# New order in the preparation and in tile 0's post stage, the normalisation of half the tiles on GpSimd, and clock products moved to where attention has ended

**Trace summary.** How to read it: one execution, slowest core, us unless ns; L and a number is a source line. 1 busy time by engine, 2 the same in 40 slices (tenths; PEclk the granted TensorE clock), 3 DMA queues, 4 the chain that set the end, 5 groups by cost and what they waited for, 6 DMA issues and landing times.

```text
span 1284.0 us, 76830 instructions
## 1 busy us (share of the span) xinstructions
PE 1131.6 (88%) x35075; PEld 740.3 (58%) x35075; DVE 616.2 (48%) x2423; ACT 663.2 (52%) x2211; POOL 403.2 (31%) x1104
## 2 busy tenths in 40 slices
PE   6788788999999999999999999999999998977787
PEld 3455555666666666666656565656565656544333
DVE  4787324454545454545454444445454535343332
ACT  2688655555555555555555555555454545422211
POOL 4632143333232324242424242323232323122200
PEclk9899688999999999999999999999999999966999
DMA  7200000000000000000000000000000000000000
GB/s 186 83 1 3 6 3 11 5 17 5 10 11 10 11 10 11 10 11 10 11 10 11 8 13 7 15 7 14 5 17 5 16 5 17 4 8 9 5 9 6
DMA packets 16185, 19.77 MB, mean 15 GB/s; under 512 B 3570, under 2 KB 14962, under 8 KB 15860
## 3 DMA queue, kind: packets, MB, share of 16 engines
q1 hardware_dynamic: 13824, 12.59, 3.5%
q10 hardware_dynamic: 2036, 2.27, 0.7%
HBM read 10.66 MB, written 2.10 MB: 10 GB/s over the span
## 4 chain that ended last, share of the span: by engine, by line
PE 59%; DVE 18%; ACT 12%; issue 7%; POOL 2%; DVEq 0%; POOLq 0%; ACTq 0%
PE bank L1542 32%; DVE bank L1223 13%; ACT hist L871 9%; PE bank L1423 6%; PE bank L1454 6%; PE bank L1472 6%; PE bank L1294 2%; PE bank L1300 1%; PE bank L1558 1%; PE bank L1531 1%; PE bank L1325 1%; ACT qT L782 1%; PE bank L1306 1%; DVE work L1168 0%; POOL nq L427 0%
## 5 line engine op out<-in xcount | busy, mean ns | idle before, releaser
L1223 DVE STREAM_TRANSPOSE bank<-bank 128x64 f32<-128x64 f32 x1024 | 271.4, 265 | 563.9 <-PE bank L1542 559.9
L1542 PE MATMUL bank<-wh,hist 128*16 128x64 f32 x16384 | 441.1, 225 | 90.3 <-ACT hist L871 62.3
L871 ACT ACTIVATE hist<-bank 128x4 f32<-128x4 f32 x1024 | 178.3, 174 | 534.8 <-DVE bank L1223 533.7
L1542 PEld LDWEIGHTS bank<-wh,hist 128*16 128x16 f32 x16384 | 258.9, 97 | 325.9 <-ACT hist L871 299.1
L1472 PE MATMUL bank<-qT,kT 96*128 96x64 bf16 x3840 | 200.5, 196 | 14.8 <-ACT spare_buf L794 4.3
L794 ACT ACTIVATE xp_buf<-bank 128x512 f32<-128x512 f32 x320 | 189.3, 593 | 4.8 <-PE bank L1472 4.7
L1472 PEld LDWEIGHTS bank<-qT,kT 96*128 96x128 bf16 x3840 | 142.6, 99 | 76.5 <-ACT xp_buf L794 17.1
L1423 PE MATMUL bank<-wf,work 128*32 128x256 f32 x2048 | 161.6, 385 | 0.5 <-issue 0.5
L1454 PE MATMUL bank<-xp_buf,vals 128*17 128x64 f32 x5120 | 143.3, 222 | 2.7 <-issue 2.6
L427 POOL TENSOR_TENSOR scal<-scal,halves 128x1 f32<-128x1 f32 (+2 forms) x180 | 106.0, 589 | 100.9 <-ACT work L815 45.3
L1306 PE MATMUL bank<-ident_bf 128*128 128x128 bf16 (+3 forms) x543 | 126.8, 258 | 0.0
(11 more groups left out here) (227 smaller groups left out, 1306.3 us busy)
## 6 DMA issues: line engine op xcount, KB each, us to landing
wf<-in_L_cond_w_f_dram SPq DMA_DIRECT2D x2, 1024.0 KB, 6.2
work<-in_x_dram SPq DMA_DIRECT2D x32, 64.0 KB, 2.2
work<-work SPq DMA_DIRECT2D x16, 128.0 KB, 2.1
out_dram<-work SPq DMA_DIRECT2D x64, 32.0 KB, 1.6
xp_buf<-in_x_dram SPq DMA_DIRECT2D x2, 768.0 KB, 17.6
wf<-in_L_cond_w_ada_dram ACTq DMA_DIRECT2D x2, 512.0 KB
xp_buf<-in_x_dram SPq DMA_DIRECT2D x2, 256.0 KB, 4.1
wf<-in_L_cond_w_ada_dram ACTq DMA_DIRECT2D x2, 256.0 KB
```

What stands on the lines that cost most here:

```text
L871: a.activation(hist[:, :, ROWS * (t + 1):ROWS * (t + 1) + B], z[:, 64:128].rearrange("p (c r) -> p c r", c=2)[:, :, B * m:B * m + B], ACT. ...
L1223: v.transpose(z[:, 64:128], z[:, 0:64]).then_inc(s["tr_v"], 1)
L1542: mm = t_.matmul(z[32 * j:32 * j + ROWS, 0:64], hist[:, c, base:base + ROWS], wh[:, c, 64 * j:64 * j + 64], start=False, stop=(c == 1 and ...
```

**Timings so far.**

| what | value |
|---|---|
| time, median of 3 | 1280.72 us |
| the profiled execution: time, span | 1285.81 us, 1284.0 us |
| busy: TensorE, its weight loads | 1131.6 us (88%), 740.3 us (58%) |
| busy: ScalarE, VectorE, GpSimd | 663.2 us, 616.2 us, 403.2 us |
| mean granted TensorE clock | 0.959 of full speed |
| chain that ended last | TensorE 59%, VectorE 18%, ScalarE 12%, issue 7%, GpSimd 2% |

**Reference program.**

```python
# layer 0: attention and a feed-forward block, in hyperbolic form, modulated by cond
ada = cond[:, None, :] @ w_ada + b_ada
sh_msa, sc_msa, g_msa, sh_mlp, sc_mlp, g_mlp = jnp.split(ada, 6, axis=-1)
xm = expmap0(layer_norm(logmap0(x)) * (1 + sc_msa) + sh_msa)
q, k, v = (_to_heads(plin(xm, w, b)) for w, b in ((w_q, b_q), (w_k, b_k), (w_v, b_v)))   # 16 heads of 16
attn = softmax(logmap0(q) @ logmap0(k).T / 4)
out_h = expmap0(attn @ logmap0(v))
x1 = mobius_add(x, expmap0(g_msa * logmap0(plin(_from_heads(out_h), w_o, b_o))))
xm = expmap0(layer_norm(logmap0(x1)) * (1 + sc_mlp) + sh_mlp)
ff = plin(plin(xm, w_f1, b_f1), w_f2, b_f2)
x = x + mobius_add(x1, expmap0(g_mlp * logmap0(ff)))
# layer 1: a recurrence over all 1024 tokens, one after the other
for t in range(1024):
    h = tanh(x[:, t] @ Wx + b + h @ Wh)
    out[:, t] = x[:, t] + h
```

**Modification.** It has four parts. (1) Clock products: FILL_1 is empty; two products of 384 columns stand in the slots after (n, t) = (13, 42), except in those with matmuls of the post stage. (2) The preparation has a new order: first statistics over 6 tiles instead of 4, the modulation in two halves, tile 0's query and its attention chunks in other pairs, the steps of one pair in a new order on each engine, w_ada's second load on another queue. The inverse root by Newton steps (11 instructions) has one step of third order and 9 instructions. (3) The normalisation of pairs 4 to 7 runs on GpSimd instead of ScalarE. (4) Tile 1's attention has tables of its own, and queries of tiles 1 and 2 stand in other slots.

```diff
-CHUNKS = {2: (0,), 3: (1,), 4: (2, 3), 5: (4,), 6: (5,), 7: (6,)}
-FIRST = 4
+CHUNKS = {2: (0,), 3: (1,), 4: (2,), 5: (3,), 6: (4, 5), 7: (6,)}
+FIRST = 6
...
-    if n + 3 >= 2 and live(n + 3):
+    if n + 3 >= 3 and live(n + 3):
         query(n + 3, t + LEAD)
-    if t >= TOK - LEAD + Q1[0] and live(n + 3):
+    if n == -2 and t >= TOK - LEAD:
+        for at in FIRST_QUERY.get(t + LEAD - TOK, ()):
+            query(2, at)
+        for at in STACK_1.get(t + LEAD - TOK, ()):
+            att(1, at)
+    if n == -1:
+        for at in STACK_2.get(t + LEAD, ()):
+            att(2, at)
+    if t >= TOK - LEAD + (Q1[0], UNIT_AT[0], 0)[max(0, -n)] and live(n + 3):
         att(n + 3, t + LEAD - TOK)
...
-FILL_1 = (2, 3, 5, 6, 12, 13, 15, 16, 18, 19, 20, 22, 23, 26, 27, 36, 46, 47, 48, 51, 52, 53, 54, 55, 58, 59, 63)
+FILL_1 = ()
+TAIL = 42
+HEAVY = {Z_TURN, T2_TURN, *WO, *F1, *Y1_TURN, *F2, *O_TURN}
+FIRST_UNIT_AT = (4, 4, 4, 4, 5, 8, 12, 12, 18, 18, 18, 21, 21, 21, 21, 22, 22, 22, 24, 24, 24, 27, 29, 31, 32, 32, 32,
+                 32, 36, 37, 38, 40)
...
+FIRST_QUERY = {0: (*Q_PE, Q_BIAS), 1: (Q_SQUARE,), 2: (Q_SUM,), 3: (Q_FACTOR,), 9: Q_SCALE}
+STACK_1 = {0: (QT[0],), 1: (QT[1],), 4: (QE[1], QE_V[1])}
+STACK_2 = {14: (Q1[0],), 15: (Q1[1],), 16: (QR,), 17: (Q2,), 18: (Q3,), 58: (QT[0],), 60: (QE[0], QE[1])}
...
 def spare(n, t):
...
     if n + (t >= TOK - LEAD) >= TILES - 1:
         return [3, 3]
+    if n + (t >= TAIL) >= TILES - 2:
+        return [] if t + LEAD in HEAVY else [3, 3]
     return [2] if t in FILL_2 else [1] if t in FILL_1 else []
...
+            def normal(m, e):          # on GpSimd, for pairs 4 to 7
+
+                i = 2 * m + e
+                pool.wait_ge(s["t1_pe"], i - 1)
+                g.tensor_scalar(xn[:, e, :], x_all[:, i, :], alpha_all[:, i:i + 1], beta_all[:, i:i + 1],
+                                ALU.mult, ALU.add).then_inc(s["xn_g"], 1)
...
-                for _ in range(3):
-                    link(v.scalar_tensor_tensor(t_, y_, -0.5, y_, ALU.mult, ALU.mult))
-                    link(v.tensor_tensor(t_, t_, x_, ALU.mult))
-                    link(v.scalar_tensor_tensor(y_, t_, 1.5, y_, ALU.add, ALU.mult))
+                link(v.scalar_tensor_tensor(t_, y_, -FIRST_A, y_, ALU.mult, ALU.mult))
+                link(v.tensor_tensor(t_, t_, x_, ALU.mult))
+                link(v.scalar_tensor_tensor(y_, t_, FIRST_B, y_, ALU.add, ALU.mult))
+                link(v.scalar_tensor_tensor(t_, y_, CUBIC, y_, ALU.mult, ALU.mult))
+                link(v.tensor_tensor(t_, t_, x_, ALU.mult))
+                link(v.scalar_tensor_tensor(t_, t_, -1.25 / CUBIC, t_, ALU.add, ALU.mult))
+                link(v.scalar_tensor_tensor(y_, t_, 1.875, y_, ALU.add, ALU.mult))
...
             def prepare(m, left):      # TensorE
-                if m:
+                if m > 1:
                     for half in range(2):
                         stacks(m - 1, 1, half)
-                if left:
+                if m and left:
                     norms(m + 1)
                     for e in range(2):
                         project(m + 1, e)
                 ks = [(kc, u) for kc in CHUNKS.get(m, ()) for u in range(4)]
+                if m == 2:
+                    for at in QT:
+                        att(0, at)
                 for k in ks[0:2]:
-                    first_scores(*k)
+                    if m > 2:
+                        first_scores(*k)
+                if m == 0:
+                    modulation(0)
                 for half in range(2):
                     stacks(m, 0, half)
-                    if left == 2:
+                    if m > 1 and left == 2:
                         turns(m + 2, half)
```

More of the change, by code:

```diff
@@ L169, with by_slot @@
       47, 48, 49, 52, 52, 52, 53)
-FILL_1 = (2, 3, 5, 6, 12, 13, 15, 16, 18, 19, 20, 22, 23, 26, 27, 36, 46, 47, 48, 51, 52, 53, 54, 55, 58, 59, 63)
+FILL_1 = ()
 FILL_2 = ()
 EARLY_FILL = (25,)
-SCORE_UNITS = {at: [u for u, x in enumerate(UNIT_AT) if x == at] for at in UNIT_AT}
-EXPS = {at: [u for u, x in enumerate(EXP_AT) if x == at] for at in EXP_AT}
-OUTPUT_CHUNKS = {at: [k for k, x in enumerate(CHUNK_AT) if x == at] for at in CHUNK_AT}
+TAIL = 42
+HEAVY = {Z_TURN, T2_TURN, *WO, *F1, *Y1_TURN, *F2, *O_TURN}
+FIRST_UNIT_AT = (4, 4, 4, 4, 5, 8, 12, 12, 18, 18, 18, 21, 21, 21, 21, 22, 22, 22, 24, 24, 24, 27, 29, 31, 32, 32, 32,
+                 32, 36, 37, 38, 40)
+FIRST_EXP_AT = (10, 10, 10, 10, 10, 10, 12, 18, 20, 22, 22, 22, 24, 24, 24, 28, 28, 28, 28, 28, 29, 29, 29, 34, 34,
+                35, 35, 35, 37, 37, 37, 43)
+FIRST_CHUNK_AT = (10, 14, 15, 15, 15, 15, 16, 16, 16, 16, 16, 16, 16, 17, 21, 21, 22, 22, 22, 24, 24, 24, 24, 24, 24,
+                  24, 24, 24, 31, 31, 31, 31, 31, 31, 31, 32, 32, 32, 33, 33, 35, 35, 37, 37, 37, 37, 37, 37, 38, 38,
+                  38, 38, 38, 38, 38, 40, 45, 46, 48, 48, 49, 57, 57, 57)
+FIRST_QUERY = {0: (*Q_PE, Q_BIAS), 1: (Q_SQUARE,), 2: (Q_SUM,), 3: (Q_FACTOR,), 9: Q_SCALE}
+STACK_1 = {0: (QT[0],), 1: (QT[1],), 4: (QE[1], QE_V[1])}
+STACK_2 = {14: (Q1[0],), 15: (Q1[1],), 16: (QR,), 17: (Q2,), 18: (Q3,), 58: (QT[0],), 60: (QE[0], QE[1])}
+def by_slot(table):
+    return {at: [k for k, x in enumerate(table) if x == at] for at in table}
+SCORE_UNITS, FIRST_UNITS = by_slot(UNIT_AT), by_slot(FIRST_UNIT_AT)
+EXPS, FIRST_EXPS = by_slot(EXP_AT), by_slot(FIRST_EXP_AT)
+OUTPUT_CHUNKS, FIRST_CHUNKS = by_slot(CHUNK_AT), by_slot(FIRST_CHUNK_AT)
 def spare(n, t):
@@ L202 @@
 LOG_STEP = 0.5 * math.log(2.0) * 2.0 ** -23
-MAGIC = float(0x5F3759DF)
+MAGIC = float(0x5F1FFFF9)
+FIRST_A, FIRST_B = 0.703952253, 0.703952253 * 2.38924456
+CUBIC = math.sqrt(0.375)
 def build(nc, x, cond, w_q, b_q, w_k, b_k, w_v, b_v, w_o, b_o, w_f1, b_f1, w_f2, b_f2, w_ada, b_ada,
@@ L276, in build @@
         y = tuple(buf.rearrange("p (e n) -> p e n", e=2) for buf in (y0, y1st))
-        bns = y[0][:, 0, 0:6 * TILES].rearrange("p (i n) -> p i n", n=6)
+        bns = y[1][:, 0, 0:6 * TILES].rearrange("p (i n) -> p i n", n=6)
         hist_flat = hist[:].rearrange("p c n -> p (c n)")
@@ L366, in _ @@
             sp.dma_start(wq[:], w_q.rearrange("(c p) n -> p c n", p=P)).then_inc(s["wq_in"], 16)
+            for c in range(DC):
+                sp.dma_start(wada[c][:, 2 * D:6 * D], w_ada[c * P:(c + 1) * P, 2 * D:6 * D]).then_inc(s["ada_in"], 16)
             for dst, w in ((wo, w_o), (wx, w_x)):
@@ L371, in _ @@
                 sp.dma_start(wh[32 * j:32 * j + 32, :, :], whv[j]).then_inc(s["w_in"], 16)
-            sp.wait_ge(s["ada_done"], 1)
+            sp.wait_ge(s["ada_done"], 2)
             for dst, w in ((wf1, w_f1), (wf2, w_f2)):
@@ L462, in clip, with logs_a @@
                 return g.tensor_scalar(dst, tmp, factor, 1.0, ALU.mult, ALU.min)
-            def logs(part, o, n):
+            def logs_a(part, o, n):
                 pool.wait_ge(s["st_v"], 2 * part + 1)
@@ L468, in logs, with logs_b @@
                 g.tensor_copy(sc(16, n, o), sc(3, n, o)).then_inc(s["st_g"], 1)
+            def logs_b(part, o, n):
                 pool.wait_ge(s["st_n"], part + 1)
@@ L489, in query @@
                         .then_inc(s["qf_g"], 1)
+            def normal(m, e):
[3 more added lines that the diff above has]
+                                ALU.mult, ALU.add).then_inc(s["xn_g"], 1)
             def prepare(m, left):
+                if m > 1 and left == 2:
+                    for e in range(2):
+                        normal(m + 2, e)
                 if left:
                     clips(m + 1)
+                if m == 1:
+                    logs_b(1, FIRST, TILES - FIRST)
                 restart()
@@ L503, in prepare @@
                     pool.wait_ge(s["v_g"], 2 * m + e + 1)
[L504 to L508, removed]
+                if m in (0, 2):
+                    query(m // 2, Q_FACTOR)
+            logs_a(0, 0, FIRST)
+            logs_b(0, 0, FIRST)
             restart()
             clips(0)
-            logs(1, FIRST, TILES - FIRST)
+            logs_a(1, FIRST, TILES - FIRST)
             restart()
@@ L617, in _ @@
             act.dma_start(bada_rest, rows_of(b_ada[2 * D:6 * D])).then_inc(s["ada_in"], 16)
-            for c in range(DC):
-                act.dma_start(wada[c][:, 2 * D:6 * D], w_ada[c * P:(c + 1) * P, 2 * D:6 * D]).then_inc(s["ada_in"], 16)
             for dst, bvec, n in ((bq, b_q, D), (bo, b_o, D), (bf2, b_f2, D)):
@@ L631, in normal @@
             def normal(m, e):
-                if m == 2 and e == 0:
+                if m == FIRST // 2 and e == 0:
                     act.wait_ge(s["st_g"], 4)
@@ L701, in prepare @@
             def prepare(m, left):
-                if left:
-                    modulated(m + 1)
-                    norms(m + 1)
-                if m:
-                    kev(m - 1, 1)
+                if m:
+                    if left:
+                        modulated(m + 1)
+                        norms(m + 1)
+                    kev(m - 1, 1)
+                if m == 2:
```

(192 more changed lines are left out.)

5 lines of the change are left out of this document (1 added, 4 removed).

**After the run.** Change in run time: -1.1%.

The changed kernel took 1265.86 us (median of 4 runs, 1262.36 to 1268.87) against 1280.35 us for the kernel before (median of 4, 1279.43 to 1280.88): a ratio of 0.9887, 95% interval 0.986 to 0.9913, or 14.5 us less. The profiled execution of the changed kernel took 1265.94 us, its span is 1263.8 us.

What follows compares the result with a forecast made beforehand. The prediction took the kernel as a preparation of some 209 us, then 1024 dependent recurrence steps. Its sum was 1280.7 - 8 (end) - 9 (preparation and first post stage) - 2 (other tiles) = about 1262 us, range 1249 to 1278.

Steps and rivals of the forecast that it cites:

- The end: From 1120 to 1180 us, where the wide products begin: if they hold the clock, 51 steps take about 51 us, minus 8 us.
- Preparation and tile 0's post stage: Before the recurrence: fewer VectorE and ScalarE instructions and a denser order bring about 9 us, a guess.
- poorly packed: Around tile 0's post chain: TensorE busy 16.2 of 20 us at clock 0.68, so a denser order should help, about 9 us.
- The other tiles: 120 small products in 300 us removed, 26.5 us of listed TensorE busy time, counted as minus 2 us.
- The way to the other side: Without small products the clock falls in every tile's light slots: 28 us lost over 14 tiles, about 1290 us; chance of slower 0.11.
- the clock stays at 1.00: In the other tiles, the granted clock was to remain at 1.00 without the small products, for minus 2 us.

**Why the prediction was right, and which term was too large.**

The forecast was 1262 us, and the change took the kernel to 1265.9 us, 14.5 us less than before. The main cause is the granted TensorE clock at the end of the run: with nothing changed but wide clock products in place of the small ones, from the point where the last tile's attention ends, the kernel before took 1271.65 us, 8.1 us less (ratio 0.9937, interval 0.9916 to 0.9958), more than half of the whole. All profiles agree on it: the last three tiles, from their first tanh to the last, took 194.0 to 194.8 us in the four kernels with the wide products and 202.0 to 203.6 us in the four without.

**The end, forecast at minus 8 us: right in mechanism and size.** The argument was that from 1120 to 1180 us only 51 steps were done, at clocks of 0.75, 0.59 and 0.50, and that the wide products begin there. The forecast's own sum is loose here, as 60 us less 51 is 9, and 51 steps at its 1.034 us are 52.7 us, so 7.3 less; 8 lies between. With the wide products, and nothing else changed, the clock read 1.00 and 59 steps were done in the same 60 us; in the changed kernel 60. The changed kernel without them fell to 0.74, 0.65 and 0.67 again and did 53. The Trainium skill, TensorE: Matmul & The Clock Gate, Part 1, says that the throttled state is the default and that activity releases it. In this stretch the trace agrees, at 0.50 before with TensorE listed busy for 6.7 to 7.5 of 10 us (1160 to 1180 us) and at 1.00 with 8.3 to 9.0 of 10 in the changed kernel.

**Preparation and tile 0's post stage, forecast at minus 9 us: the mis-sized term.** With the new order alone the kernel took 1274.75 us, 4.6 us less (ratio 0.9964, so 1.7 to 7.4 us). The prediction called this size a guess from low clocks, and it took "poorly packed" for time that denser packing wins. Two things stand against that. Putting tile 0's output copy (the start of its post stage) ahead alone began it 4.1 us earlier and the recurrence 0.3 us earlier, and the time did not change (ratio 0.9997): this stretch is a chain, and an early link waits at the next. And the low clock stayed: at the same instructions TensorE did 366 matmuls in 16 us at clock 0.50 in one execution and 495 at 1.00 in another, and the stretch from tile 0's output copy to the first step took 65.6 us and 60.4 us. The new order did bring the output copy forward: it began at 145.7 to 148.7 us in three profiled executions with the old order and at 137.8 to 144.5 us in four with the new. How much of this is the savings on VectorE (two instructions of eleven) and ScalarE (two normalisations in four pairs), how much the order of the preparation, and how much the place of the copy itself, no run separates. Of the lead at the copy, part was lost again before the first step. With 20 more wide products put there the clock read 1.00 from 160 to 176 us in the profiled execution (61.4 us from copy to first step), but the timed runs were no faster than the changed kernel's (0.9909 against 0.9887). Which part of the order brings the 4.6 us is not settled. With tile 1's attention spread over the slots of the other tiles the changed kernel took 1269.4 us in place of 1265.9, a difference that the intervals don't part.

**The other tiles, forecast at minus 2 us with the clock staying at 1.00: no gain that can be told from none.** Removing only the small products gave 1279.68 us, ratio 0.9995 (0.9979 to 1.0011), or 0.6 us less; the forecast's 2 us lie in the interval, and so does nothing. That they stood in slots with room, as argued, fits. The profiles of before and after show 6 us won in tiles 0 to 12, but that is how executions differ: steps done from 212 to 1120 us were 874, 874, 878 and 882 in four profiled executions with the small products and 875, 876, 876 and 880 in four without.

**The way to the other side: it exists, but small.** The rival forecast that without small products the clock falls in every tile and costs 28 us. With them removed from the kernel before, the clock did fall five times between 260 and 1070 us, to 0.83 or 0.89 over 10 or 15 us each, with no loss that the time shows. The changed kernel's profile read 1.00 from 212 to 1120 us, but the changed kernel with tile 1's attention in even slots fell twice there and the one with 20 more wide products in front three times. None of the four executions with small products fell between 215 and 1120 us. So the step "the clock stays at 1.00" was not quite right: the small products did hold the clock at these few places, and it was worth nothing that the times or the counts of steps show.

**What to carry to other kernels.**

Look at the granted clock slice by slice before adding or removing products that only hold it: here they paid where real work had thinned out, in the last eighth of the run (8.1 us), and brought or cost nothing measurable beside dense work (ratio 0.9995 with them removed). In the thin stretch one product of 128 columns in 27 of 64 slots did not hold the clock, and two of 384 columns in 37 of the first 74 slots did; whether the width or the amount made the difference was not tested. A stretch with a low clock is not by itself a stretch that a new order shortens: follow the chain, and move a link ahead only if the next one can follow.

**What the runs showed of the hardware.**

A high listed busy share did not bring the clock back. From 160 to 176 us in the changed kernel TensorE was listed busy for 15.0 of 16 us at a granted clock of 0.50, nearly all of it attention matmuls of 64 columns. Part of that share is the low clock itself, at which each of them is listed longer (311 ns against 220 ns for those of the attention outputs at full clock). From 1120 to 1140 us it was listed busy for 7.5 and 8.6 of 10 us, with products of 384 columns among them, and the clock was 1.00. The Trainium skill, TensorE: Matmul & The Clock Gate, section "HAM oscillation — how this bites in real kernels", puts the loss down to gaps in which TensorE idles. Here the clock fell at 160 us; in the 8 us before it TensorE was listed busy for 5.7 us, and the longest gap was 1.2 us. The 0.50 then stood over a stretch with 1 us of idle time in 16, so the absence of long gaps was not sufficient. What made the difference no run here shows.

The same instructions met the clock differently from execution to execution, and tile 0's output copy, which stands behind the same instructions in both, began at 139.3 us in one and at 144.5 us in the other. The changed kernel's four runs lie within 6.5 us and the four of before beside them within 1.5 us, but the 20 and 13 runs of the kernel before beside the experiments spread over 8 us too.
